# Routing coefficients of a mixture of experts: repeated over partitions by DMA from DRAM in place of a matmul per chunk

**Profiler page.** One profiled execution on the slowest core, in us unless ns is written; L12 is line 12 of the kernel. 1 busy time (PEld: TensorE's weight loads), 2 busy tenths in 40 slices (PEclk: granted clock), 3 DMA queues, 4 the chain that ended last, 5 costly groups with the idle time before them and its releaser, 6 DMA issues. The chain is left out here.

```text
span 499.8 us, 14869 instructions
## 1 busy us (share of the span) xinstructions
PE 406.1 (81%) x5675; PEld 315.1 (63%) x5687; DVE 387.7 (78%) x931; ACT 353.9 (71%) x674; POOL 291.1 (58%) x338
## 2 busy tenths in 40 slices
PE   6577879999999999999998574670787139999996
PEld 5446758988888888888886431360565124666664
DVE  7896877888889888888888599965577677666665
ACT  3985868999898998999884477840999146645553
POOL 3656687567675877667442737024799511666652
PEclk9759999999999999999999955755555557999999
DMA  8402600000000000000000060027000000000000
GB/s 216 130 1 65 125 1 2 3 3 4 1 0 0 3 2 1 0 1 2 4 3 1 4 169 0 0 39 161 4 2 3 2 0 1 1 2 23 22 22 22
DMA packets 19790, 13.07 MB, mean 26 GB/s; under 512 B 10324, under 2 KB 17388, under 8 KB 19732
## 3 DMA queue, kind: packets, MB, share of 16 engines
q1 hardware_dynamic: 18472, 10.57, 8.6%
q0 software_dynamic: 608, 1.10, 1.1%
q10 hardware_dynamic: 652, 0.62, 0.6%
HBM read 6.64 MB, written 1.05 MB: 15 GB/s over the span
## 5 line engine op out<-in xcount | busy, mean ns | idle before, releaser
L1133 POOL TENSOR_TENSOR gprob<-gprob 128x512 f16<-128x512 f32 x64 | 76.5, 1210 | 54.7 <-ACT gprob L1436 54.4
L2486 POOL TENSOR_TENSOR inter<-inter 128x512 f16<-128x512 f32 x30 | 34.7, 1158 | 23.7 <-ACT inter L2538 23.7
L1436 ACT CAST gprob<-gprob 128x512 f16<-128x512 f32 x64 | 38.0, 617 | 14.0 <-DVE gprob L1523 14.0
L1523 DVE SCALAR_TENSOR_TENSOR gprob<-psG,prob 128x512 f32<-128x512 f32 x64 | 41.0, 683 | 6.2 <-issue 3.7
L1515 DVE TENSOR_REDUCE negmax<-aux 128x4 bf16<-128x512 f32 x64 | 41.6, 682 | 2.2 <-PE aux L1248 1.5
L2228 POOL TENSOR_TENSOR cmat<-cmat 128x512 f16<-128x512 f32 x32 | 35.8, 1164 | 9.5 <-ACT cmat L2305 9.5
L2531 ACT ACTIVATE act_g<-psEG 128x512 f32<-128x512 f32 x32 | 19.1, 597 | 30.7 <-PE psEU L2653 30.2
L2616 DVE TENSOR_TENSOR prod<-act_g,psEU 128x512 f32<-128x512 f32 x32 | 22.0, 687 | 23.3 <-ACT act_g L2531 23.2
L1417 ACT ACTIVATE qT<-aux,biasT 128x128 f32<-128x128 f32 x124 | 35.4, 373 | 4.9 <-PE aux L1225 4.9
L1460 ACT ACTIVATE prob<-psS 128x512 f32<-128x512 f32 x64 | 34.9, 602 | 4.6 <-PE psS L1266 4.5
L1293 PE MATMUL psV<-vx,gprob 128*128 128x65 f16 x768 | 34.2, 194 | 4.5 <-issue 2.0
(11 more groups left out here) (368 smaller groups left out, 1176.7 us busy)
## 6 DMA issues: line engine op xcount, KB each, us to landing
kS<-ctxT SPq DMA_DIRECT2D x16, 128.0 KB, 2.6
out_dram<-x_sb SPq DMA_DIRECT2D x4, 256.0 KB, 2.3
qS<-qT POOLq DMA_DIRECT2D x7, 128.0 KB, 6.2
qS<-qT SPq DMA_DIRECT2D x5, 128.0 KB, 4.8
raw<-in_L_xattn_Wq_dram SPq DMA_DIRECT2D x1, 512.0 KB, 10.6
raw<-in_L_xattn_Wk_dram SPq DMA_DIRECT2D x1, 512.0 KB, 8.5
raw<-in_L_xattn_Wv_dram SPq DMA_DIRECT2D x1, 512.0 KB, 7.4
raw<-in_L_xattn_Wo_dram SPq DMA_DIRECT2D x1, 512.0 KB, 6.9
```

Of the source, the lines that this page charges most:

```text
L1133: nc.gpsimd.tensor_tensor(side(gprob2[:, pair, 1], z), side(gprob[:, pair], z), side(gprob2[:, pair, 0], z), ALU.subtract).then_inc(gplo_r ...
L1436: nc.scalar.copy(side(gprob2[:, pair, 0], z), side(gprob[:, pair], z)).then_inc(gphi_ready, 1)
L1523: v.scalar_tensor_tensor(out=side(gprob[:, pair], z), in0=psG[z][:], scalar=1e-6 * G_UP, in1=side(prob[:, pair], z), op0=ALU.max, op1=ALU. ...
L2486: nc.gpsimd.tensor_tensor(inter2[:, ring, 1], inter[:, ring], inter2[:, ring, 0], ALU.subtract).then_inc(lo_ready, 1)
```

**Starting point.**

- time, median of 3 (lowest to highest): 501.75 us (501.16 to 503.82)
- profiled execution: time, span: 501.57 us, 499.8 us
- busy in 435 to 445 us (10 us): TensorE, VectorE, ScalarE, GpSimd: 9.89, 6.52, 5.23, 7.15 us
- granted clock of TensorE, 405 to 415 us, and 420 to 500 us: 0.50, 1.00
- 16 fp32 transposes at 406 to 410 us, clock 0.50: each: 421 ns
- 16 bf16 transposes of the coefficients (L2702), clock 1.00: each; 8 of them in a row: 221 ns; 0.63 us
- coefficients ready, first routed chunk's `inter`: 422.8 us, 425.39 us
- last routed up product begins; last down product ends: 491.22 us, 496.4 us
- output of a tile, 256 KB: from issue to landing: 2.3 us
- highest rate that the DMA queues show in a fortieth of the span: 216 GB/s

**Reference program.**

```python
B, S, H = (2, 256, 128)
E, K, F_EXP, F_SHARED = (16, 2, 64, 128)
T = b * s
x_flat = x.reshape(T, h)
shared_out = silu(x @ shared_gate_w) * (x @ shared_up_w) @ shared_down_w
router_probs = softmax(x_flat @ router_w, axis=-1)
topk_probs, topk_idx = jax.lax.top_k(router_probs, K)
coeff = einsum('tk,tke->te', topk_probs, one_hot(topk_idx, E))

def expert_step(acc, ws):
    g, u, d, c = ws
    inter = silu(x_flat @ g) * (x_flat @ u)
    return (acc + inter @ d * c[:, None], None)
routed, _ = jax.lax.scan(expert_step, zeros((T, h)), (gate_w, up_w, down_w, coeff.T))
return routed.reshape(b, s, h) + shared_out
```

**Change tried.** The turned coefficients are copied to SBUF in fp32 (16 partitions), stored to a DRAM scratch, one transfer for each tile of 512 rows, and read back for each chunk by one 256 KB transfer that repeats each of the two experts' rows over 64 partitions, into a ring of eight in SBUF. The product with `spread`, the split into three bf16 parts, and the making of `spread` on GpSimd are gone. The four tiles' turnings are all made before the loop, in fp32. VectorE weights chunk n-3 after the product of chunk n (`PROD_LAG`), and TensorE makes the down products of chunk n-6 (`LAG`) after the gate and up products of chunk n.

```diff
-    LAG = 3
-    SHARED_AT = 3
+    LAG = 6
+    PROD_LAG = 3
+    SPREADS = 8
+    SHARED_AT = 1
...
-    coef3 = sb("coef3", [P, B, NSPLIT, E1], BF16, scope)
+    coef = sb("coef", [P, SPREADS, TG * P], F32, scope)
...
+    coef_dram = nc.dram_tensor("coef_dram", (NT, E1, TG * P), F32, kind="Internal").ap()
...
-        return flat(psY[1 - t % 2][:]).bitcast(BF16)[0:K3, TG * P * (t // 2):TG * P * (t // 2) + TG * P]
+        return (psC[1][0:E1], psC[0][0:E1], flat(psY[1][0:E1]), flat(psY[0][0:E1]))[t]
...
+            def spread(n):
+                t, e = divmod(n, EC)
+                if e == 0:
+                    sp.wait_ge(coef_out[t], 16)
+                after(sp, inter_ready, n - SPREADS + 1)
+                rows = coef_dram[t, 2 * e:2 * e + 2].unsqueeze(1).to_broadcast([2, FX, TG * P])
+                sp.dma_start(coef[:, n % SPREADS], rows).then_inc(coef_in[n % SPREADS], 16)
+
+            for t in range(NT):
+                sp.wait_ge(coefT_ready, t + 1)
+                sp.dma_start(coef_dram[t], flat(coefT[:, TG * t:TG * t + TG])).then_inc(coef_out[t], 16)
+            for n in range(EC * NT):
+                spread(n)
+                if n >= SPREADS + LAG + EC and (n - SPREADS - LAG) % EC == 0:
+                    store((n - SPREADS - LAG) // EC - 1)
+            for t in range((EC * NT - 1 - SPREADS - LAG) // EC, NT):
+                store(t)
...
-                if n:
-                    high(n - 1)
-                if t < NT - 1 and e == SHARED_AT + 2:
+                if n > PROD_LAG:
+                    high(n - PROD_LAG - 1)
+                if t < NT - 1 and e == SHARED_AT + 5:
                     shared_high(t + 1)
-            high(EC * NT - 1)
+            for n in range(EC * NT - PROD_LAG - 1, EC * NT):
+                high(n)
...
-            order.then(v.tensor_tensor(prob[:], prob[:], over(best), ALU.mult))
-            for part in range(NSPLIT):
-                order.then(v.tensor_copy(coef3[:, :, part], prob[:]))
-                if part < NSPLIT - 1:
-                    order.then(v.tensor_tensor(prob[:], prob[:], coef3[:, :, part], ALU.subtract))
-            v.engine_nop().then_inc(coef_ready, 1)
+            v.tensor_tensor(prob[:], prob[:], over(best), ALU.mult).then_inc(coef_ready, 1)
...
+            def weighted(n):
+                dve.wait_ge(prod_ready, n + 1)
+                dve.wait_ge(coef_in[n % SPREADS], 16 * (n // SPREADS + 1))
+                after(dve, lo_ready, n - RING + 1)
+                v.tensor_tensor(inter[:, n % RING], prod[:, n % RING], coef[:, n % SPREADS],
+                                ALU.mult).then_inc(inter_ready, 1)
+
             for n in range(EC * NT):
                 t, e = divmod(n, EC)
                 dve.wait_ge(g_ready, n + 1)
+                after(dve, inter_ready, n - RING + 1)
                 v.tensor_tensor(prod[:, n % RING], act_g[:, n % RING], psU[n % BANKS][:],
                                 ALU.mult).then_inc(prod_ready, 1)
                 if t and e == LAG:
                     residual(t - 1)
-                dve.wait_ge(prod_ready, n + 1)
-                dve.wait_ge(c_psum, n + 1)
-                after(dve, lo_ready, n - RING + 1)
-                v.tensor_tensor(inter[:, n % RING], prod[:, n % RING], psC[n % BANKS][:],
-                                ALU.mult).then_inc(inter_ready, 1)
+                if PROD_LAG <= n < EC * NT - 1:
+                    weighted(n - PROD_LAG)
+            for n in range(EC * NT - 1 - PROD_LAG, EC * NT):
+                weighted(n)
...
-            def coefficients(n):
-
-                t, e = divmod(n, EC)
-                if e == 0:
-                    pe.wait_ge(coefT_ready, t + 1)
-                after(pe, inter_ready, n - BANKS + 1)
-                mm_(psC[n % BANKS][:], spread[:, e].rearrange("k a f -> k (a f)"), coefT[:, TG * t:TG * t + TG],
-                    start=True, stop=True).then_inc(c_psum, 1)
-
...
-                    mm = nc.tensor.transpose(coef_bank(t)[:, P * j:P * j + P],
-                                             coef3[:, TG * t + j].rearrange("p k e -> p (k e)"), identb[:])
+                    mm = nc.tensor.transpose(coef_bank(t)[:, P * j:P * j + P], prob[:, TG * t + j], ident[:])
...
-            turn_coefficients(0)
-            turn_coefficients(1)
-            pe.wait_ge(const_ready, 2)
-            for n in range(BANKS):
-                coefficients(n)
-            for t in (2, 3):
-                pe.wait_ge(coefT_ready, t - 1)
+            for t in range(NT):
                 turn_coefficients(t)
             for n in range(EC * NT):
                 if n >= BANKS:
                     routed(n)
-                    coefficients(n)
```

More of the change, by code:

```diff
@@ L162, in build @@
         for name, shape, dt in (("order_i", [P, E1], mybir.dt.int32), ("desc", [P, E1], F32),
-                                ("coefT", [P, B, P], BF16), ("spread", [P, EC, 2, FX], BF16)):
+                                ("coefT", [E1, B, P], F32)):
             later[name] = sb(name, shape, dt)
@@ L1778, in _ @@
             nc.gpsimd.memset(ahead["rowX"][:], 1.0).then_inc(ahead["rows_set"], 1)
-            spread, order_i = later["spread"], later["order_i"]
+            order_i = later["order_i"]
             order.add(nc.gpsimd.iota(order_i[:], pattern=[[-1, E1]], base=E1, channel_multiplier=0))
-            order.add(nc.gpsimd.memset(spread[:], 0.0))
-            order.add(nc.gpsimd.memset(later["coefT"][:], 0.0))
             order.sync()
             nc.gpsimd.tensor_copy(later["desc"][:], order_i[:]).then_inc(later["moe_const"], 1)
-            for part in range(NSPLIT):
[L1786 to L1789, removed]
         @block.scalar
@@ L2401, in moe_phase @@
     NT = B // TG
-    K3 = NSPLIT * E1
     RING = 4
     BANKS = 2
-    LAG = 3
-    SHARED_AT = 3
+    LAG = 6
+    PROD_LAG = 3
+    SPREADS = 8
+    SHARED_AT = 1
     PARTS = ((0, 0), (0, 1), (1, 0))
@@ L2413, in moe_phase @@
     rw2 = later["rw2"]
-    desc, coefT, spread, const_ready = (later[k] for k in ("desc", "coefT", "spread", "moe_const"))
+    desc, coefT, const_ready = (later[k] for k in ("desc", "coefT", "moe_const"))
     xn = sb("xn4", [P, B, P], F32, scope)
@@ L2441, in moe_phase @@
     coef_ready, coef_psum, coefT_ready = sem("moe_coef_ready"), sem("moe_coef_psum"), sem("moe_coefT_ready")
+    coef_in = [sem(f"moe_coef_in{k}") for k in range(SPREADS)]
+    coef_out = [sem(f"moe_coef_out{t}") for t in range(NT)]
+    coef_dram = nc.dram_tensor("coef_dram", (NT, E1, TG * P), F32, kind="Internal").ap()
     sh_read, sh_made, sh_hi, sh_lo = (sem(n) for n in ("moe_sh_read", "moe_sh_made", "moe_sh_hi", "moe_sh_lo"))
-    gu_psum, g_ready, prod_ready, c_psum, inter_ready, hi_ready, lo_ready, down_done, y_ready, stored = (
-        sem(n) for n in ("moe_gu_psum", "moe_g_ready", "moe_prod_ready", "moe_c_psum", "moe_inter_ready",
+    gu_psum, g_ready, prod_ready, inter_ready, hi_ready, lo_ready, down_done, y_ready, stored = (
+        sem(n) for n in ("moe_gu_psum", "moe_g_ready", "moe_prod_ready", "moe_inter_ready",
                          "moe_hi_ready", "moe_lo_ready", "moe_down_done", "moe_y_ready", "moe_stored"))
@@ L2465, in _, with store @@
         def _(sp):
-            for t in range(NT):
+            def store(t):
                 sp.wait_ge(y_ready, t + 1)
@@ L2525, in coefT_out @@
                 act.wait_ge(coef_psum, t + 1)
-                nc.scalar.copy(flat(coefT[0:K3, TG * t:TG * t + TG]), coef_bank(t)).then_inc(coefT_ready, 1)
+                nc.scalar.copy(flat(coefT[:, TG * t:TG * t + TG]), coef_bank(t)).then_inc(coefT_ready, 1)
             def gate(n):
@@ L2543, in _ @@
                 gate(n)
-            coefT_out(0)
-            coefT_out(1)
+            for t in range(NT):
+                coefT_out(t)
             shared_high(0)
-            coefT_out(2)
-            coefT_out(3)
             for n in range(EC * NT):
@@ L2579, in _ @@
             dve.sem_inc(shifted, 1)
-            dve.wait_ge(const_ready, 2)
+            dve.wait_ge(const_ready, 1)
             for k in range(2):
```

**Forecast.** TensorE was taken to bound the last stage: 6.8 us of removed products, less 1 us for the start and 3 for contention (2 loop, 1 tail), gave -2.8 us, so 499.0 us, range 494.5 to 504.5.

**Effect.** Slower: a run takes 20.8% more time than it did.

| | before | after |
|---|---|---|
| time, median (lowest to highest) | 502.78 us (501.16 to 504.09) | 605.94 us (604.6 to 610.36) |
| ratio after / before | | 1.2081, 95% interval 1.2044 to 1.2118 |
| profiled execution: time, span | 501.57 us, 499.8 us | 605.64 us, 603.9 us |
| first weighting starts, last weighting starts | 425.39 us, 493.42 us | 435.45 us, 596.35 us |
| mean granted clock of TensorE over the span | 0.853 | 0.802 |

The kernel is 21% slower. Of the 102.9 us by which the last weighting comes later, 10.1 lie before the first weighting (425.39 to 435.45 us). The other 92.9 lie between the first and the last: 68.0 us before, 160.9 us after, 5.19 us a chunk where it was 2.19.

A forecast was written before the change was run, and what follows sets the result against it.

The forecast's parts named there:

- a 256 KB load every 1.96 us asks 134 GB/s of queues that showed 216: Coefficient loads in the last stage's loop: store and reload should hide behind four chunks of products, at no charge.
- the case the other way at 512 us: Loop: product, low part, weighting in strict turn, 2.54 us a chunk against 2.18, 11 us over 32; slower had chance 0.22.
- The removed products: Last stage, TensorE: 32 coefficient products of 0.21 us each go, 6.8 us, all on the path.
- The start: Before the loop: 16 fp32 transposes replace 16 bf16 ones, all done before the loop, some 1 us more.
- Contention of VectorE and GpSimd: Weighting with two SBUF operands and GpSimd's low part may exclude each other: 2 us charged for the loop, 1 for the tail.
- 1.85 us for a pair in strict turns: Loop: low part 1.16 plus weighting 0.69 us a chunk if they exclude each other, against TensorE's 1.96.
- 2.15 with the shared chunk's work: Loop: the same strict turns with the shared chunk's two GpSimd ops, 2.15 us against TensorE's 2.04 with its shared downs.
- The tail: After the last gate product: three more weightings of 0.69 us against three more chunks of down products, about 2.0 us: near zero.
- The forecast sum without the load: Whole kernel: -6.8 + 1 + 3 = -2.8 us, with store and reload taken as hidden.
- The two terms that the forecast had at zero: Tail: late weightings against late down products, near zero; loop: store and reload of coefficients, hidden behind four chunks of products.

**Why the prediction was wrong, point by point.**

**The main cause: each load of coefficients ran on about 2 of the 16 DMA engines, and came every 5.2 us.** A load brings one chunk of work its coefficients, 256 KB in one transfer. The kernel with the change takes 605.9 us against 502.8. VectorE waited 111.5 us for these loads. Meanwhile the DMA engines showed a busy share of 0.13, which is 2.1 engines, and 52 GB/s. A load's source had the dimensions 2 x 64 (repeated) x 512. With the same bytes in two transfers whose outermost dimension is 64 ("the repaired kernel" below), it took 501.1 us at 199 GB/s. Two other runs parted repetition from dimension. Different rows in place of repeated ones, with the outermost dimension still 2, took 606.4 us at 52 GB/s. One row repeated 128 times in one transfer, the outermost dimension 128, took 503.3 us at 225 GB/s. So it was neither the repetition nor the number of transfers. The single packets show the same: in the changed kernel two were in flight for 82% of 455 to 475 us and never more than four, in the repaired one 10.2 on average in 435 to 445 us, and a 2 KB packet took a median of 84 ns in both. The sources at 52 GB/s also had three dimensions, those at 199 and 225 GB/s two; no run parted that from the outermost dimension. The Trainium skill, "DMA: Bandwidth & Descriptors", section "Why a DMA increments its semaphore by 16 and not by 1", states the rule: a transfer runs on the largest number of engines up to 16 that divides the slowest dimension of both access patterns, where dimensions of size 1 don't count. By this rule the load, with 2 outermost in its source and 128 in its destination, has two engines, and the trace agrees: 2.1 busy.

**The step that failed: "a 256 KB load every 1.96 us asks 134 GB/s of queues that showed 216", so that store and reload would hide.** The 216 GB/s is a rate of other transfers, at the start of the kernel; it was taken as a property of the queues, for any shape. The load reached 52 GB/s, so one took 5.0 us and not the 1.96 that would have hidden it. A term that was booked as zero was worth 105 us: 605.9 with it against 501.1 with the loads on all engines. The range of 494.5 to 504.5, and the case the other way at 512 us (each chunk in strict turn on VectorE and GpSimd), knew only the engines' order, and had no case in which the new DMA sets the pace.

**The removed products: right.** The forecast was 6.8 us off TensorE's path, 0.21 for each of the 32 products that spread the coefficients. In the repaired kernel, the down products in the undisturbed part of the loop came every 1.97 us against 2.18 before. Over 32 chunks this is 6.7 us. In the kernel as changed it was worth nothing, since TensorE itself waited 56.4 us for VectorE's products.

**The start: the price of the transposes about right, the late first weighting left out.** 1 us was charged for 16 fp32 transposes in place of the bf16 ones. Its stated working, half of 421 ns against the pitch of the bf16 ones (0.63 us for eight), gives about 2 us and not 1; eight took 1.04 us where eight took 0.63, so 0.8 in all. In the repaired kernel they took from 423.44 to 425.18 us, where the stretch of transposes and first coefficient products took 423.59 to 425.98 before, so TensorE came to its third routed chunk no later. The cost came a few chunks on: the first weighting had its load only at 430.24 us (425.39 before), and TensorE stood for about 1.1 us before the matmuls of 431.78. The forecast had that hidden.

**Contention of VectorE and GpSimd: the size about right, the picture of strict turns not.** The forecast had read it from a different operation of VectorE that took 1.38 us beside GpSimd and 0.41 alone, and charged 3 us for it, 2 in the loop and 1 in the tail. In the repaired kernel the low part on GpSimd rose from 1.16 to a mean of 1.47 us and the weighting from 0.69 to 1.08. With one operand of the weighting in PSUM in place of SBUF and all loads kept, they fell to 1.16 and 0.68 us, and the kernel from a ratio of 0.9982 (0.9962 to 1.0002) to 0.9922 (0.9892 to 0.9952). That is 3.0 us, 1.2 to 4.8 by the intervals. In the profiled executions 1.8 us of it lie in the loop (third routed up product to last: 59.3 us against 57.5) and 1.5 in the tail. It isn't the loads that slow GpSimd: with loads for the first eight chunks only, the low part still took a median of 1600 ns. The Trainium skill, "SBUF — State Buffer", section "Who interferes with whom", says that a VectorE instruction with two SBUF inputs contends with a GpSimd instruction that reads SBUF; the trace agrees.

But the forecast's 1.85 us for a pair in strict turns, and 2.15 with the shared chunk's work, as a pace of the loop, did not come. Where nothing else bound them, a pair took 1.56 us, and late in the loop TensorE kept its 1.97. Most of the loop's share came in its first chunks, as it caught up after the late first weighting. So the agreement in size is in part luck. In the kernel as changed the contention didn't show (1154 and 692 ns), since the two engines sat waiting for loads.

**The tail: too small.** The forecast set four late weightings against three more chunks of down products and called it zero, apart from the contention. From the start of the last up product to the end of all down products it took 5.2 us before (491.22 to 496.38). With the loads repaired and one operand of the weighting in PSUM it took 8.7 us (486.01 to 494.72), with both in SBUF 10.2 us (485.17 to 495.38). The three chunks of down products moved behind the last up product explain 2.0 us of the first 3.5, and TensorE's waits for the low parts 2.0 us (1.19, 0.55 and 0.28), where it waited 0.5 before. So the deeper order alone gave back about 1.5 us, and the contention 1.5 more.

**Where the gain went once the loads were repaired.** The forecast sum without the load was -2.8 us; the repaired kernel measured -0.9 us (interval -1.9 to +0.1). Inside the last stage, from the start of the second routed chunk's up product (422.85 us before, 422.79 us repaired), the last up product starts 68.4 us later before and 62.4 repaired, 6.0 us gained. 2.0 of these are down products that only moved behind it. The rest of the stage up to the last residual takes 5.2 and 10.25 us, 5.05 us lost. The two terms that the forecast had at zero, 1.5 us of the deeper order in the tail and 1.1 of the late first weighting, are enough for the 1.9 us by which the repaired kernel missed the sum.

Left open: an order in which the weightings come sooner at the end, with the loads on all engines, was not tried. That this would bring gain is only argued.

**What to carry to other kernels.**

Before a transfer is booked as hidden, write down the outermost dimension of its source and of its destination: a repeat put inside a dimension of 2 gave 52 GB/s, and the same bytes with 64 or 128 outermost 199 to 225. When an engine waits for DMA and the DMA share is low (0.13 here), ask first how many engines each transfer runs on; here it was about two. When an operand moves from PSUM to SBUF, look for what GpSimd does beside it. When work is put deeper behind the matmuls, count what is left after the last one.

**What the runs showed of the hardware.**

- Repeating a row cost nothing by itself: one 2 KB row read 128 times in one transfer came at 225 GB/s, and with 2 outermost 128 different rows came at 52 GB/s like the repeated ones. A repeated row is read from HBM each time, though: the kernel's HBM reads rose from 6.64 to 15.03 MB, which is 32 x 256 KB more.
- SyncE is held up by narrow transfers: issuing a load took it a median of 5.0 us in the changed kernel, and 0.32 us for a load with 128 outermost. The first eight loads wait for no buffer, and of these the third already took 2.5 us and the fourth 5.6. The stores of the output stood in the same queue: 12.7 us from issue to landing against 2.3.
- The granted clock fell while TensorE waited for loads: 0.50 in 455 to 465 us of the changed kernel, 1.00 in all of the loop before. It did not set the pace: with different rows in the loads it was 0.84 in the same stretch, and the kernel took 606.4 us all the same.
